# Three loads issued from ScalarE's queue, and small matmuls in TensorE's first waits

## The chip, the cores and the metric

The kernel runs on all 8 cores of one Trainium2 chip, as one program per core with its own four batches. The time is device microseconds of the slowest core. Inside a core, TensorE (PE) multiplies matrices into PSUM, VectorE (DVE), ScalarE (ACT) and GpSimd (POOL) work elementwise, and DMA engines move data between HBM and SBUF on commands that an engine's queue issues. SyncE (SP) only issues such commands.

## The reference

One cross-attention block with a second, small attention through four "context attention" tokens:

```python
enc, ca = ctx[:, :124, :], ctx[:, 124:, :]          # x: 32x128x320, ctx: 32x128x192
query, keyt, valt = x @ Wq, enc @ Wk, enc @ Wv
hs = mha(query, keyt, valt)                          # 8 heads of 40
ca_q1 = einsum('btc,th->bch', ca, Wq_ca)[:, indices, :]
ca_hs1 = mha(ca_q1, x, x)
ca_q2 = ca_hs1 @ Wq
ca_hs2 = mha(ca_q2, ca @ Wk_ca, ca @ Wv_ca)
out = (hs + ca_hs2) @ Wout + b_out + x
```

Each core has four of the 32 batches. All is float32; the kernel reaches that precision by splitting operands into a high and a low part and adding up the products of the parts.

## The kernel before

Every engine has one program written out by hand, in which the order of the code is the order of the work; engines wait for each other on named semaphores.

**Loads.** All loads are issued by SP, in the order in which they are first needed: `xT[0]` (the first batch's input, transposed), the three 128-row chunks of `wq` (L334 to L336), `cT[0]` (the first context block, for two batches), `wk`, small constants, two loads of context rows (behind a wait for a memset), `wv`, then `caT`, `wkca` and `wvca`, the next inputs, `wqT`, `wout`, the second context block `cT[1]`, and the rest.

**Start of ScalarE.** ACT first loads its function table (L860), then rounds what lands: `x_h` from `xT[0]`, `wq_h` chunk by chunk, `c_h` from `cT[0]`, `wk_h` in two halves, all by the helper at L792. Then come the copies of the first queries to SBUF (`m_parts`, `q_nat`), `wv_h`, and the copies of keys and queries. DVE makes the low parts: `x_l`, `wq_l` (L992), `c_l`, `wk_l` (L1171).

**Start of TensorE.** L710 issues 8 matmuls of 512 columns on a zeroed tile, whose result nobody reads. Then `project_first_queries` makes queries of batch 0 in three chunks, each as soon as its `wq` chunk is rounded (L489, L492, L494). `project_keys` makes keys of two batches in two halves of ten matmuls of 256 columns (L517 to L521); the first half waits for `wk_split`. Between the halves four transposes of the queries run (L528). Then the first scores (`scores_B`, L570) wait for `m_stacked`, which DVE makes from the transposed queries; `last_rows` (L540) waits for `caT`, `wkca` and `wvca`; `project_values` (L464) waits for `wv_split`; and so on through the four batches, with TensorE hardly ever waiting again.

Of the kernel before, what the change touches and what calls it, by code (L numbers as in the profile page):

```python
# [18 lines left out]

CORES = 8  # L20
WARM_UP = 8
B_ALL, S, H, CAD, T, HEADS = 32, 128, 320, 192, 4, 8
B = B_ALL // CORES
D = H // HEADS
# [5 lines left out]
NX, NC = 3, 2  # L30
# [267 lines left out]
def xattn_kernel(nc, x, xT, cT, c_rows, caT, wq, wk, wv, wkca, wvca, wqT, wout, bias, const, out, vw_parts):  # L298
# [3 lines left out]
    with ctx:  # L302
        m = tensors(nc, ctx)
        s = semaphores(nc, ctx)
# [26 lines left out]
        @block.sync  # L331
        def _(sp):

            sp.dma_start(m.xT[:, 0, :, :], xT[0]).then_inc(s.xT_loaded[0], 16)  # L334
            for k in range(NX):
                sp.dma_start(m.wq[:, k, :], wq[:, k, :]).then_inc(s.wq_loaded[k], 16)  # L336
            sp.dma_start(m.cT[:, 0, :, :], cT[0]).then_inc(s.cT_loaded[0], 16)
            sp.dma_start(m.wk[:, :, :], wk).then_inc(s.wk_loaded, 16)
            sp.dma_start(m.const[:, :], const).then_inc(s.const_loaded, 16)
            sp.wait_ge(s.c_zeroed, 1)  # L340
            for slot in range(2):
                at = SLOT * slot + D
                sp.dma_start(m.c_raw[at:at + NM * T, :, :], c_rows).then_inc(s.c_loaded, 16)
            sp.dma_start(m.wv[:, :, :], wv).then_inc(s.wv_loaded, 16)
            for t, src in ((m.caT, caT), (m.wkca, wkca), (m.wvca, wvca)):
                sp.dma_start(t[:], src).then_inc(s.ca_loaded, 16)
            sp.dma_start(m.xT[:, 1, :, :], xT[1]).then_inc(s.xT_loaded[1], 16)
            sp.dma_start(m.x[:, 0, :, :], x[0]).then_inc(s.x_loaded[0], 16)
            sp.dma_start(m.wqT[:, :, :], wqT).then_inc(s.wqT_loaded, 16)
            sp.dma_start(m.wout[:, :, :], wout).then_inc(s.wout_loaded, 16)  # L350
            sp.dma_start(m.cT[:, 1, :, :], cT[1]).then_inc(s.cT_loaded[1], 16)
            sp.dma_start(m.bias[:, :], bias).then_inc(s.bias_loaded, 16)
            sp.dma_start(m.x[:, 1, :, :], x[1]).then_inc(s.x_loaded[1], 16)
            for b in range(2, B):
                sp.dma_start(m.xT[:, b, :, :], xT[b]).then_inc(s.xT_loaded[b], 16)
                sp.dma_start(m.x[:, b, :, :], x[b]).then_inc(s.x_loaded[b], 16)


            sp.wait_ge(s.vw_rounded, 1)
            sp.dma_start(vw_parts[0], m.vw_h[:, :].bitcast(f32)).then_inc(s.vw_stored, 16)  # L360
            sp.wait_ge(s.vw_split, 1)
            sp.dma_start(vw_parts[1], m.vw_l[:, :].bitcast(f32)).then_inc(s.vw_stored, 16)
            sp.wait_ge(s.vw_stored, 32)
            for n, part in enumerate(V2_PARTS):
                sp.dma_start(m.vw[n * HT:(n + 1) * HT, :, :].bitcast(f32),
                             vw_parts[part].rearrange("(b r) d -> r b d", b=B)).then_inc(s.vw_placed, 16)

            for b in range(B):
                sp.wait_ge(s.y_added, b + 1)
                sp.dma_start(out[b], m.y[:, b, :]).then_inc(s.stored, 16)  # L370
            sp.wait_ge(s.stored, 16 * B)
# [86 lines left out]
        def _(pe):  # L458
            mm = nc.tensor.matmul
# [10 lines left out]
            def project_queries(b, chunks):  # L470
# [7 lines left out]
                if NX - 1 in chunks:  # L478
                    last.then_inc(s.qm_made, 1)

            def project_first_queries():

                pe.wait_ge(s.x_rounded, 1)
                pe.wait_ge(s.wq_zeroed, 1)
                for k in range(NX):
                    pe.wait_ge(s.wq_rounded, k + 1)
                    if k == NX - 1:
                        pe.wait_ge(s.x_split, 1)
                    mm(m.r0[:, 0:H + HT], m.x_h[:, 0, k, :], m.wq_h[:, k, :], start=(k == 0), stop=False)  # L489
                    if k < NX - 1:  # L490
                        pe.wait_ge(s.x_low, 1)
                        mm(m.r0[:, 0:H + HT], m.x_l[:, 0, k, :], m.wq_h[:, k, :], start=False, stop=False)  # L492
                    pe.wait_ge(s.wq_split, k + 1)
                    last = mm(m.r0[:, 0:H + HT], m.x_h[:, 0, k, :], m.wq_l[:, k, :], start=False, stop=(k == NX - 1))  # L494
                last.then_inc(s.qm_made, 1)

            def project_values(b):
# [208 lines left out]


            pe.wait_ge(s.warm_zeroed, 1)
            for _ in range(WARM_UP):
                mm(m.s_bank[0][:, :], m.warm[:, :], m.warm[:, 0:1].to_broadcast([128, 512]), start=True, stop=True)  # L710

            project_first_queries()
            pe.wait_ge(s.wk_zeroed, 4)
            pe.wait_ge(s.wk_split, 2)
            project_keys(0, 0, m.t_bank[0])
# [74 lines left out]
        def _(act):  # L790
# [58 lines left out]
            def exp_A(b, u):  # L849
# [5 lines left out]
                nc.scalar.activation(m.p_hi[0:SE, u, :, :], blocks(m.t_bank[u], SE, PAIRS), ACT.Exp  # L855
                                     ).then_inc(s.p_hi_made, 1)


            act.wait_ge(s.p3_zeroed, 1)
            nc.scalar.activation(m.p3[:, 0:1], m.p3[:, 0:1], ACT.Exp).then_inc(s.table_loaded, 1)  # L860
# [512 lines left out]
```

## Time and profile before

| | |
|---|---|
| time, median of 3 runs | 76.65 us (76.49 to 77.18) |
| span of the profiled core (slowest of 8) | 74.6 us (all cores 73.3 to 74.6) |
| the profiled execution's own time | not given; the median lies 2.05 us above the span |
| TensorE busy | 67.0 us, 90% of the span |
| ScalarE, VectorE, GpSimd busy | 41.3, 51.0, 26.6 us |
| chain that ended last | TensorE 75%, DMA 10%, VectorE 5% |

The span is the time from the first instruction to the last on one core; what lies around it is launch and end. The profile's first part gives busy time by engine, the chain that ended last says which work set the end, and the timeline gives each instruction with the idle time before it and what ended that.

### The profile page before, as it was taken

Reading aid. Unit: us, or ns where it says so; the run is one execution under the profiler, and the core shown is the slowest. Engines: PE = TensorE matmul, PEld = TensorE weight load, DVE = VectorE, ACT = ScalarE, POOL = GpSimd, SP = SyncE. Lnnn points to the kernel's source line nnn. Section 1 sums busy time; section 2 is a strip of 40 time slices with the busy share of each in tenths; the row PEclk is TensorE's granted clock in tenths of the full one; section 3 lists DMA queues with packets and bytes.
Section 4 is the critical chain, followed back from the end, with each engine's and each line's share of the span. In section 5 each row is a group of like instructions: output and inputs, shape, how many; then the busy total and the mean of one; then the engine's idle time right before and its main releaser. Section 6 shows DMA issues by size and latency. Waiting matters only on the chain.

```text
span 74.6 us, 1743 instructions; the slowest of 8 cores (73.3 to 74.6 us)
## 1 busy us (share of the span) xinstructions
PE 67.0 (90%) x629; PEld 54.3 (73%) x629; DVE 51.0 (68%) x142; ACT 41.3 (55%) x98; POOL 26.6 (36%) x45
## 2 busy tenths in 40 slices
PE   4955846999999999999999999999999999998950
PEld 1303516998897899977977998987798998795730
DVE  3051559288499968318997951999883989979860
ACT  6332357735067809994457992636895438941400
POOL 5991000003229500188462089057047059200000
PEclk9999999999999999999999999999999999999998
DMA  0958999999992000004243002000000200000013
GB/s 3 249 89 194 319 233 234 336 360 301 251 352 101 4 0 0 0 0 174 55 113 110 0 0 97 0 0 0 0 0 9 88 4 0 0 9 0 0 43 133
DMA packets 4448, 7.20 MB, mean 97 GB/s; under 512 B 744, under 2 KB 2920, under 8 KB 4440
## 3 DMA queue, kind: packets, MB, share of 16 engines
q1 hardware_dynamic: 4440, 7.09, 33.1%
q8 instruction: 5, 0.08, 0.5%
q14 instruction: 3, 0.02, 0.1%
HBM read 6.11 MB, written 0.98 MB: 95 GB/s over the span
## 4 chain that ended last, share of the span: by engine, by line
PE 75%; DMA 10%; DVE 5%; SPq 3%; ACT 1%; issue 1%
DMA wk<-in_wk 10%; PE s_bank L631 7%; PE b_bank L550 6%; PE r L464 6%; PE b_bank L601 6%; PE t_bank L640 5%; PE a_bank L656 4%; PE b_bank L609 4%; PE r L465 4%; PE r L528 4%; PE r L467 2%; PE a_bank L561 2%; PE t_bank L588 2%; PE a_bank L540 2%; PE s_bank L570 2%; SPq L336 2%
## 5 line engine op out<-in xcount | busy, mean ns | idle before, releaser
L436 POOL TENSOR_TENSOR p_lo<-pA,p_hi 124x512 f16<-124x512 f32 x6 | 7.0, 1163 | 12.8 <-ACT p_hi L855 12.1
L1044 DVE TENSOR_REDUCE maxB<-s_bank 128x4 f32<-128x512 f32 x8 | 5.3, 686 | 2.0 <-PE s_bank L570 1.8
L410 POOL TENSOR_TENSOR x_l<-xT,x_h 128x256 fp32r<-128x256 f32 x3 | 2.2, 730 | 12.2 <-ACT x_h L792 12.0
L1044 DVE TENSOR_REDUCE maxA<-s_bank 128x4 f32<-128x496 f32 x8 | 5.3, 667 | 1.1 <-PE s_bank L631 1.0
L631 PE MATMUL s_bank<-kT,qT 64*128 64x124 f32 x64 | 5.7, 284 | 0.0
L1077 DVE TENSOR_TENSOR shift<-s_bank,maxA 128x496 f32<-128x496 f32 x8 | 5.4, 671 | 0.0
L847 ACT ACTIVATE pB<-t_bank 128x512 f32<-128x512 f32 x8 | 4.3, 593 | 1.6 <-PE t_bank L588 1.6
L1025 DVE SCALAR_TENSOR_TENSOR m_st<-r,const 128x512 bf16<-128x512 f32 x4 | 3.0, 752 | 3.0 <-PE r L528 3.0
L631 PEld LDWEIGHTS s_bank<-kT,qT 64*128 64x128 f32 x64 | 4.8, 187 | 0.3 <-issue 0.2
L852 ACT ACTIVATE pA<-t_bank 124x512 f32<-124x512 f32 x8 | 4.8, 597 | 0.3 <-PE t_bank L640 0.3
L420 POOL TENSOR_TENSOR v_res<-v_nat,v_hi 124x320 f32<-124x320 f32 x4 | 3.1, 771 | 5.1 <-ACT v_nat L792 5.0
L640 PE MATMUL t_bank<-ident,shift 128*124 128x128 f32 x32 | 4.9, 276 | 0.0
L855 ACT ACTIVATE p_hi<-t_bank 124x512 f16<-124x512 f32 x8 | 4.8, 600 | 0.0
L710 PE MATMUL s_bank<-warm 128*128 128x512 bf16 x8 | 3.6, 631 | 1.0 <-DVE warm L974 1.0
L601 PE MATMUL b_bank<-pB,x 128*64 128x128 f32 x64 | 4.4, 279 | 0.0
L656 PE MATMUL a_bank<-v_hi,p_hi 124*128 124x41 bf16 x32 | 4.4, 182 | 0.0
L656 PE MATMUL a_bank<-v_mid,p_lo 124*128 124x41 bf16 x32 | 4.3, 181 | 0.0
L656 PE MATMUL a_bank<-v_hi,p_lo 124*128 124x41 bf16 x32 | 4.3, 180 | 0.0
L656 PE MATMUL a_bank<-v_lo,p_hi 124*128 124x41 bf16 x32 | 4.3, 180 | 0.0
L656 PE MATMUL a_bank<-v_mid,p_hi 124*128 124x41 bf16 x32 | 4.3, 181 | 0.0
L423 POOL TENSOR_TENSOR v_lo<-v_res,v_mid 124x320 bf16<-124x320 f32 x4 | 3.3, 825 | 2.8 <-ACT v_mid L792 2.8
L550 PE MATMUL b_bank<-k2blk,wqT 128*128 128x128 f32 (+1 forms) x24 | 4.3, 308 | 0.0
(191 smaller groups left out, 217.1 us busy)
## 6 DMA issues: line engine op xcount, KB each, us to landing
x<-in_x SPq DMA_DIRECT2D x4, 256.0 KB, 10.5
xT<-in_xT SPq DMA_DIRECT2D x4, 192.0 KB, 9.0
wqT<-in_wqT SPq DMA_DIRECT2D x1, 768.0 KB, 9.3
out<-y SPq DMA_DIRECT2D x4, 160.0 KB, 1.8
wq<-in_wq SPq DMA_DIRECT2D x3, 176.0 KB, 5.3
cT<-in_cT SPq DMA_DIRECT2D x2, 256.0 KB, 8.8
wout<-in_wout SPq DMA_DIRECT2D x1, 480.0 KB, 10.2
vw<-vw_parts SPq DMA_DIRECT2D x3, 160.0 KB, 3.7
```

The costliest lines, as they stand in the source:

```text
L436: g.tensor_tensor(m.p_lo[0:SE, u, :, :], m.pA[0:SE, u, :, :], m.p_hi[0:SE, u, :, :], ALU.subtract).then_inc(s.p_split, 1)
L464: mm(dst, act_h(k), w_h[:, k, :], start=(k == 0), stop=False)
L550: last = mm(m.b_bank[:, ch * 128:(ch + 1) * 128], m.wqT[chunk_rows(j), j, ch * 128:(ch + 1) * 128], m.k2blk[chunk_rows(j), j, :], start=(j ...
L601: last = mm(m.b_bank[slot_rows(u), ch * S:(ch + 1) * S], m.x[:, b, 2 * ch + u, :], m.pB[:, u, ch, :], start=True, stop=True)
L631: last = mm(m.s_bank[u][:, ch * SE:(ch + 1) * SE], m.qT[slot_rows(u), b % 2, ch, :], m.kT[slot_rows(u), b // 2, ch, at:at + SE], start=Tru ...
L640: last = nc.tensor.transpose(m.t_bank[u][0:SE, ch * S:(ch + 1) * S], m.shift[:, u, ch, :], m.ident[:, :])
L656: last = mm(m.a_bank[:, h * (D + 1):(h + 1) * (D + 1)], p[0:SE, u, ch, :], val[0:SE, b % 2, h, :], start=(n == 0), stop=(n == len(pairs) - 1))
L847: nc.scalar.activation(m.pB[:, u, :, :], blocks(m.t_bank[u], S, PAIRS), ACT.Exp).then_inc(s.expB_made, 1)
L852: nc.scalar.activation(m.pA[0:SE, u, :, :], blocks(m.t_bank[u], SE, PAIRS), ACT.Exp).then_inc(s.expA_made, 1)
L855: nc.scalar.activation(m.p_hi[0:SE, u, :, :], blocks(m.t_bank[u], SE, PAIRS), ACT.Exp).then_inc(s.p_hi_made, 1)
L1044: v.tensor_reduce(dst, scores, AX.X, ALU.max).then_inc(sem, 1)
L1077: v.tensor_tensor(m.shift[:, u, :, :], scores_of_A(u), over(m.maxA[:, u, :], SE), ALU.subtract).then_inc(s.shifted, 1)
```

## The change

Two things are changed. First, the loads of `cT[0]`, `wk` and `wv` leave SP's queue and are issued by ScalarE as its first instructions, ahead of the table load. Second, the 8 warm-up matmuls of 512 columns become 20 of 256, and the same small matmul (on the zeroed tile, result not read) is put 4 times behind the first chunk of `wq`, 2 times behind the second, and 6 times ahead of the first keys.

```diff
-WARM_UP = 8
+WARM_UP, WARM_COLS = 20, 256
+WARM_BEFORE_CHUNK, WARM_BEFORE_KEYS = (4, 2), 6
...
-            sp.dma_start(m.cT[:, 0, :, :], cT[0]).then_inc(s.cT_loaded[0], 16)
-            sp.dma_start(m.wk[:, :, :], wk).then_inc(s.wk_loaded, 16)
             sp.dma_start(m.const[:, :], const).then_inc(s.const_loaded, 16)
...
-            sp.dma_start(m.wv[:, :, :], wv).then_inc(s.wv_loaded, 16)
...
+            def keep_warm(n):
+                for _ in range(n):
+                    mm(m.s_bank[0][:, 0:WARM_COLS], m.warm[:, :], m.warm[:, 0:1].to_broadcast([128, WARM_COLS]),
+                       start=True, stop=True)
...
+                    if k < NX - 1:
+                        keep_warm(WARM_BEFORE_CHUNK[k])
...
-            for _ in range(WARM_UP):
-                mm(m.s_bank[0][:, :], m.warm[:, :], m.warm[:, 0:1].to_broadcast([128, 512]), start=True, stop=True)
-
+            keep_warm(WARM_UP)
             project_first_queries()
+            keep_warm(WARM_BEFORE_KEYS)
             pe.wait_ge(s.wk_zeroed, 4)
...
+            act.dma_start(m.cT[:, 0, :, :], cT[0]).then_inc(s.cT_loaded[0], 16)
+            act.dma_start(m.wk[:, :, :], wk).then_inc(s.wk_loaded, 16)
+            act.dma_start(m.wv[:, :, :], wv).then_inc(s.wv_loaded, 16)
 
             act.wait_ge(s.p3_zeroed, 1)
```

TensorE's start, from the warm-up to the first keys (`r` is the PSUM bank of the queries, `t_bank` that of the keys). Before:

```order
L710 MATMUL s_bank<-warm 128x512 x8
L489 MATMUL r<-wq_h,x_h 128x352
L492 MATMUL r<-wq_h,x_l 128x352
L494 MATMUL r<-wq_l,x_h 128x352
L489 MATMUL r<-wq_h,x_h 128x352
L492 MATMUL r<-wq_h,x_l 128x352
L494 MATMUL r<-wq_l,x_h 128x352
L489 MATMUL r<-wq_h,x_h 128x352
L494 MATMUL r<-wq_l,x_h 128x352
L517 MATMUL t_bank<-c_h,wk_h 128x256
```

And with the change:

```order
L481 MATMUL s_bank<-warm 128x256 x20
L492 MATMUL r<-wq_h,x_h 128x352
L495 MATMUL r<-wq_h,x_l 128x352
L497 MATMUL r<-wq_l,x_h 128x352
L481 MATMUL s_bank<-warm 128x256 x4
L492 MATMUL r<-wq_h,x_h 128x352
L495 MATMUL r<-wq_h,x_l 128x352
L497 MATMUL r<-wq_l,x_h 128x352
L481 MATMUL s_bank<-warm 128x256 x2
L492 MATMUL r<-wq_h,x_h 128x352
L497 MATMUL r<-wq_l,x_h 128x352
L481 MATMUL s_bank<-warm 128x256 x6
L522 MATMUL t_bank<-c_h,wk_h 128x256
```

The real work keeps its order; the fillers stand behind each chunk of the queries, ahead of the wait of the next.

ScalarE's start with the change, and SP's behind it; before, ScalarE began at the table load, and SP had the three loads in its own row.

```order
L863 DMA cT<-in_cT 128x512
L864 DMA wk<-in_wk 128x640
L865 DMA wv<-in_wv 128x640
L868 ACT_TABLE_LOAD
L868 ACTIVATE p<-p 128x1
```

```order
L335 DMA xT<-in_xT 128x384
L337 DMA wq<-in_wq 128x352 x3
L338 DMA const<-in_const 128x33
L342 DMA c_raw<-in_c_rows 24x512
L342 DMA c_raw<-in_c_rows 24x512
L344 DMA caT<-in_caT 96x32
L344 DMA wkca<-in_wkca 96x640
L344 DMA wvca<-in_wvca 96x640
```

So the two queues issue side by side, and everything that SP issues behind `wq` moves up.

## Rows read from the trace of the kernel before

**Rows 1.** The page: span, shares of the chain that ended last

```profile
span 74.6 us, 1743 instructions; the slowest of 8 cores (73.3 to 74.6 us)
...
PE 75%; DMA 10%; DVE 5%; SPq 3%; ACT 1%; issue 1%
```

**Rows 2.** Chain of waits of core 7: start, length, what

```profile
3.06 7.55 DMA wk<-in_wk
...
11.78 0.55 PE t_bank L517
...
13.83 0.21 PE t_bank L520
...
14.25 0.85 PE r L528 x4
...
16.17 0.12 PE t_bank L517
...
16.77 0.32 PE s_bank L570 x2
...
30.48 0.59 PE r L528 x4
```

**Rows 3.** Timeline of TensorE, core 7: start, length, line, work, idle before

```profile
0.99 3.60 PE L710 MATMUL s_bank<-warm 128*128 128x512 bf16 x8 [0.99 <-DVE warm L974]
5.48 0.63 PE L489 MATMUL r<-wq_h,x_h 128*128 128x352 f32 x1 [0.90 <-ACT wq_h L792]
...
7.55 0.66 PE L489 MATMUL r<-wq_h,x_h 128*128 128x352 f32 x1 [0.85 <-ACT wq_h L792]
...
11.78 0.55 PE L517 MATMUL t_bank<-c_h,wk_h 128*128 128x256 f32 x1 [1.65 <-DVE wk_l L1171]
...
27.68 0.60 PE L640 MATMUL t_bank<-ident,shift 128*124 128x128 f32 x4
28.03 0.36 PE L517 MATMUL r<-c_h,wk_h 128*128 128x256 f32 x1
```

**Rows 4.** Core 2, stretches: sixth value PEclk, the granted clock

```profile
4.00:6.00 2.00, 1.38 (x5) 0.48 (x3) 1.13 (x3) 0.56 (x2) 1.77 (x4) 1.00 0.59 107
...
8.00:10.00 2.00, 1.06 (x2) 0.42 (x2) 1.14 (x3) 1.27 (x3) 0.00 (x0) 0.50 0.99 275
```

**Rows 5.** Core 2, timeline of TensorE: second query chunk, first scores

```profile
6.49 0.43 PE L489 MATMUL r<-wq_h,x_h 128*128 128x352 f32 x1 [0.64 <-ACT wq_h L792]
...
15.43 0.39 PE L570 MATMUL s_bank<-m_st,c_st 64*128 64x512 bf16 x2
```

**Rows 6.** Timeline of ScalarE, core 7

```profile
0.73 1.28 ACT L860 ACT_TABLE_LOAD   x1 [0.73 <-PEq L1366]
...
8.37 0.50 ACT L792 ACTIVATE wq_h<-wq 128x352 fp32r<-128x352 f32 x1 [0.88 <-DMA wq<-in_wq]
9.12 0.63 ACT L792 ACTIVATE c_h<-cT 128x512 fp32r<-128x512 f32 x1 [0.26 <-DMA cT<-in_cT]
10.63 0.83 ACT L792 ACTIVATE wk_h<-wk 128x320 fp32r<-128x320 f32 x2 [0.87 <-DMA wk<-in_wk]
...
12.41 0.36 ACT L792 ACTIVATE q_nat<-m_parts 128x192 f32<-128x192 bf16 x1
...
24.73 1.07 ACT L847 ACTIVATE pB<-t_bank 128x512 f32<-128x512 f32 x2
```

**Rows 7.** Stretches of core 7; last columns: granted clock, DMA share, GB/s

```profile
2.00:2.50 0.50, 0.50 (x3) 0.15 (x1) 0.00 (x0) 0.22 (x2) 0.50 (x2) 1.00 0.90 304
...
4.00:4.50 0.50, 0.50 (x2) 0.00 (x0) 0.47 (x2) 0.00 (x0) 0.43 (x2) 1.00 0.14 31
```

**Rows 8.** DMA issues of core 7: size of each, us from issue to landing

```profile
wvca<-in_wvca SPq DMA_DIRECT2D x1, 240.0 KB, 7.9
```

**Rows 9.** Timeline of SP, core 7: issue of wvca; and of DVE: first stacked keys

```profile
7.29 0.57 SPq L346 DMA_DIRECT2D wvca<-in_wvca  x1
15.15 0.75 DVE L1025 SCALAR_TENSOR_TENSOR m_st<-r,const 128x512 bf16<-128x512 f32 x1 [1.60 <-PE r L528]
```

## The prediction

> **What bounds the kernel now.** I read the page first: the chain that ended last lies for 75% on TensorE and for 10% on a DMA [rows 1]. The chain in order of time shows where: it runs through the load of `wk`, issued at 3.06 and landed 7.55 us later, at 10.61, and from 11.78 on it is TensorE nearly without a break [rows 2]. So two things count: when the keys can start, and how fast TensorE goes from there. What is saved ahead of a point that TensorE reaches without waiting moves everything behind it.
>
> The speed is the second thing to see. A key matmul of 256 columns takes 0.21 us of the chain at 13.83 and 0.12 us at 16.17 [rows 2]. 256 columns in 0.21 us is the 1.2 GHz level, in 0.12 us about the 2.4 GHz level. Core 7's column for the granted clock says 1.00 even at 2.00 and 4.00 [rows 7], so for this core I read the level from the pace. What came before the rise is 4.4 us of work without a hole, from 11.78 to 16.17. What came before that is holes: TensorE idled 0.90 us ahead of the first query chunk, 0.85 us ahead of the second, and 1.65 us ahead of the keys [rows 3]. Core 2 shows the same from the other side: a granted clock of 1.00 from 4 to 6 us and 0.50 from 8 to 10 [rows 4], with a query matmul at 0.43 us [rows 5] where core 7 needs 0.66 [rows 3]. It had risen behind the warm-up and fell in the holes between the chunks, and its keys ran at 1.2 GHz again.
>
> **The warm-up and the fillers: their price.** The warm-up has 20 × 256 = 5,120 columns against 4,096. At the pace of 0.21 us for 256 that is 4.2 us, from 0.99 to 5.2; the first chunk starts at 5.48 [rows 3], so it costs nothing on core 7. Where the chunk comes 0.3 us sooner it waits as much, and the next chunk's wait takes it up. The 4 fillers take 0.84 us at most (0.85 us of idle stand there), the 2 fillers 0.42, and the 6 ahead of the keys 1.26 us against 1.65 us of idle [rows 3]. All lie under waits for the DMAs; if that cover went (keys ready over a microsecond sooner), the six would cost up to 1.3 us at the low level and 0.7 at the high one. I book nothing.
>
> **The clock: the gain.** Between 11.78 and the first scores at 16.77 [rows 2] there are 20 key matmuls and four transposes; 15 key matmuls run at the low level. At the high level 14 of them save 0.21 − 0.12 = 0.09 us each, 1.26 us. The first, 0.55 us with its pipeline fill, would take 0.36 as the same work does at 28.03 [rows 3]: 0.19. The transposes take 0.85 us for four, and 0.59 at 30.48 [rows 2]: 0.26. Together 1.7 us. Between those, two other engines must keep up. ScalarE finishes the placed queries at 12.77 [rows 6], and the faster first half would end at 11.78 + 0.36 + 9 × 0.12 = 13.2, so the transposes still don't wait. VectorE's stacking takes 0.75 us [rows 9] behind them: 13.2 + 0.59 + 0.75 = 14.6, while the second half ends at 13.2 + 0.59 + 1.2 = 15.0. The bounds of this term are 0 (the clock stays as it was) and 1.7.
>
> **The loads: what the second queue does.** No row shows two queues at work, so I bound it. `cT[0]` and `wk` (576 KB) are issued nearly 2 us sooner. If nothing else moved, ScalarE's idle times of 0.26 us ahead of `c_h` and 0.87 us ahead of `wk_h` [rows 6] would vanish and the keys would start 1.1 us sooner. But the last chunk of `wq` stands ahead of both in ScalarE's order. It was rounded at 8.37 [rows 6], behind 720 KB (`xT[0]` and `wq`), while 576 KB more had landed by 10.61 [rows 2], at 257 KB per us. If the queues share equally, up to 720 KB of ScalarE's loads go ahead of it: all 576, and 144 of `wv`. It then lands at 10.61 + 144/257 = 11.2, which is 2.8 us late. At the other end it is not late at all: the DMA engines were busy for only 0.14 of the time from 4.0 to 4.5, moving 31 GB/s against 304 at 2.0 to 2.5 [rows 7], and a second queue could use that. So the start of the keys moves by −1.1 to +1.7 us. Neither end is nearer in the rows: I take the middle, +0.3.
>
> The Trainium skill speaks against this part of the change. Its page "DMA: Bandwidth & Descriptors", section "Issuing engines are not separate DMA queues", says that commands from several engines run on the same 16 DMA engines and interleave, so that only issue time is saved. By that rule the move is towards +1.7, and the sum would be 76.65 − 1.7 + 1.7, no change; the idle stretch in [rows 7] is what speaks against it, and no row here shows two queues.
>
> **Other moved work.** ScalarE issues three commands first; at no more than 0.57 us each [rows 9] its table load of 1.28 us [rows 6] and what follows end by 4.0, ahead of the first `wq` chunk, which TensorE gets at 5.48. Nothing. SP issues `wvca` about three commands sooner; before, it landed at 7.29 + 7.9 = 15.2 [rows 8, 9]. The matmuls that need it stand behind the first scores, which would end at about 15.4 + 0.3. Nothing, with 0.5 us to spare; what is late next, if the keys come sooner still, is this load. Further on, ScalarE starts the exponentials at 24.73 [rows 6], a time set by the second context block's load and not by TensorE, and TensorE's transposes at 27.68 [rows 3] need the first of the two, done at about 25.3. So at most about 2.4 us of shift can pass this point; 1.4 can.
>
> **The sum.** −1.7 + 0.3 = −1.4 us. The median of 76.65 stands for the profiled execution, whose own time isn't given (its span is 74.6, the rest 2.05). Forecast: **75.2 us**.
>
> **The rivals.**
> 1. *The gap is filled.* The second queue uses the idle DMA time, `wq` is not late, and the clock is up: −1.7 − 1.1 = −2.8, held to −2.4 by the exponentials: 74.2. For it: [rows 7]. Against it: the engines were at 0.90 of busy time just before.
> 2. *The clock is not kept.* The fillers run twice as fast once the clock is up, so 4 of them cover 0.5 us, and the holes are still there on a core or two of the eight; one is enough, as the slowest core counts. Core 2 fell with the chunks 1.5 us apart. Keys at the low level, start at +0.3: 76.9; with part of it warm 76.2. I take 76.6.
> 3. *The queries are late, the clock is up.* Equal sharing gives +1.7 against −1.7: 76.6.
> 4. *The slower side: equal sharing and a low clock.* The late chunks of `wq` widen the very holes that the fillers should cover, so that the clock falls as in core 2. The price is +1.7: 78.3. The point from which it decides: each 0.1 us by which the last `wq` chunk lands past 8.37 + 1.1 = 9.5 costs 0.1 us, and with a low clock the kernel is slower by over 1% from a landing at 10.3.
>
> **How the numbers follow.** Forecast case 0.44, rival 1 0.13, rival 2 0.25, rival 3 0.09, rival 4 0.09. A range of 74.0 to 77.3 holds the forecast, rivals 1, 2 and 3; it leaves out rival 4 and a bit at either end. A change of 1% (0.77 us) is about what can be told from none. Faster by over 1%: nearly all of the forecast case, rival 1 and a little of rival 2, 0.57. Within 1%: most of rivals 2 and 3, 0.27. Slower: rival 4 and the bad end of rival 2, 0.16.
>
> **What would show it.** In the changed kernel: key matmuls that start 0.12 us apart from the first on, on every core; the rounding of the last `wq` chunk at 9.5 to 10, not 8.4; the keys' start at 12.1 (between 10.7 and 13.5); no idle row of TensorE ahead of `last_rows`; first scores at about 15.4 instead of 16.8; and from there the same distances to the end as before. The forecast is wrong if any core's granted clock shows 0.50 while its keys run, if the last `wq` chunk lands near 8.4 or near 11.2, or if a wait of TensorE appears behind the scores that gives the gain back.

## The result: 78.0 us, slower by 1.3%

The changed kernel took 77.97 us (median of 4 runs, 77.65 to 78.89), the kernel before 76.64 us beside it. The ratio is 1.0132, with a 95% interval of 1.0067 to 1.0196. Timed again with later experiments it was 78.43 against 76.85 us, ratio 1.0178 (1.0113 to 1.0243). The forecast of 75.2 us had the wrong sign, and the range of 74.0 to 77.3 did not hold the time. A ratio leaves out executions more than 1.5% above the kernel's fastest; where such executions belong to the kernel itself, every time is listed.

The page of the changed kernel, slowest core 0, its span, two of its DMA queues and the chain that ended last:

```profile
span 76.0 us, 1791 instructions; the slowest of 8 cores (74.3 to 76.0 us)
...
q1 hardware_dynamic: 4008, 6.18, 26.7%
q10 hardware_dynamic: 432, 0.92, 4.4%
...
PE 76%; DMA 12%; DVE 4%; SPq 2%; ACT 1%; issue 1%
DMA wq<-in_wq 12%; PE s_bank L636 7%; PE b_bank L555 6%; PE r L462 6%; PE b_bank L606 5%; PE t_bank L645 5%; PE a_bank L661 4%; PE b_bank L614 4%; PE r L463 3%; PE r L533 3%; PE r L465 2%; PE a_bank L566 2%; PE t_bank L593 2%; PE a_bank L54
```

The span grew by 1.4 us against [rows 1]. The DMA in the chain is no longer the load of `wk` but that of `wq`: what ScalarE got sooner wasn't what it had to wait for. The chain in order of time on the same core (start, length, what):

```profile
2.12 8.81 DMA wq<-in_wq
10.93 0.02 issue
10.95 0.51 ACT wq_h L796
11.46 0.04 issue
11.50 0.66 PE r L492
12.16 0.55 PE r L497
12.71 1.31 PE s_bank L481 x6
14.02 0.21 PE t_bank L522
```

The last chunk of `wq` landed at 10.93 us; it was rounded at 8.37 before [rows 6]. Its two matmuls, then the six fillers at the low pace of 0.21 us, stand behind it, and the keys follow. The timelines of ScalarE and TensorE on this core show where the lateness begins (start, length, line, work, idle before):

```profile
5.46 0.52 ACT L796 ACTIVATE x_h<-xT 128x384 fp32r<-128x384 f32 x1 [1.82 <-DMA xT<-in_xT]
7.21 0.50 ACT L796 ACTIVATE wq_h<-wq 128x352 fp32r<-128x352 f32 x1 [1.23 <-DMA wq<-in_wq]
...
11.36 0.61 ACT L796 ACTIVATE c_h<-cT 128x512 fp32r<-128x512 f32 x1
11.88 0.81 ACT L796 ACTIVATE wk_h<-wk 128x320 fp32r<-128x320 f32 x2
```

```profile
0.99 4.45 PE L481 MATMUL s_bank<-warm 128*128 128x256 bf16 x20 [0.99 <-DVE warm L982]
7.85 0.63 PE L492 MATMUL r<-wq_h,x_h 128*128 128x352 f32 x1 [2.41 <-ACT wq_h L796]
...
13.67 0.56 PE L522 MATMUL t_bank<-c_h,wk_h 128*128 128x256 f32 x1
...
18.06 0.39 PE L575 MATMUL s_bank<-m_st,c_st 64*128 64x512 bf16 x2
```

Against [rows 3, 6], the context and `wk` are rounded without a wait: they had landed at 5.5 and 7.8 us. The first query chunk starts at 7.85 instead of 5.48, behind a hole of 2.41 us instead of 0.90. The keys start 1.9 us later (13.67 against 11.78) and the first scores 1.4 us later (18.06 against 16.70 in TensorE's timeline). On this core, as on core 7 before, the column of the granted clock says 1.00 at low paces too, so the level is again read from the pace: keys 0.21 us apart from 13.67 to 15.95. From the first scores to the end it is 57.9 us in both (74.6 − 16.70 and 76.0 − 18.06), so the whole loss is made in the first 18 us. On the mean of the eight cores the last `wq` chunk is rounded at 11.15 against 7.98 us, the keys start at 13.84 against 11.47 and the first scores at 17.24 against 16.18.

### The profile page after: what moved, and what is told of

It reads as the page before. It is cut to its first block, busy times and chain, and to the rows that moved or that the text cites. A ratio compares the mean times of both kernels' runs of the same rounds, so it can differ in the third digit from the quotient of the medians.

```text
span 76.0 us, 1791 instructions; the slowest of 8 cores (74.3 to 76.0 us)
## 1 busy us (share of the span) xinstructions
PE 69.3 (91%) x653; PEld 57.1 (75%) x653; DVE 50.5 (66%) x142; ACT 41.0 (54%) x98; POOL 26.5 (35%) x45
## 4 chain that ended last, share of the span: by engine, by line
PE 76%; DMA 12%; DVE 4%; SPq 2%; ACT 1%; issue 1%
DMA wq<-in_wq 12%; PE s_bank L636 7%; PE b_bank L555 6%; PE r L462 6%; PE b_bank L606 5%; PE t_bank L645 5%; PE a_bank L661 4%; PE b_bank L614 4%; PE r L463 3%; PE r L533 3%; PE r L465 2%; PE a_bank L566 2%; PE t_bank L593 2%; PE a_bank L545 2%; PE s_bank L481 2%; PE s_bank L575 2%
## 5 line engine op out<-in xcount | busy, mean ns | idle before, releaser
L481 PE MATMUL s_bank<-warm 128*128 128x256 bf16 x32 | 7.7, 422 | 1.0 <-DVE warm L982 1.0
L481 PEld LDWEIGHTS s_bank<-warm 128*128 128x128 bf16 x32 | 4.3, 148 | 3.1 <-DVE warm L982 1.0
L492 PE MATMUL r<-wq_h,x_h 128*128 128x352 f32 x3 | 1.9, 645 | 2.6 <-ACT wq_h L796 2.6
```

The source lines that it names most:

```text
L481: mm(m.s_bank[0][:, 0:WARM_COLS], m.warm[:, :], m.warm[:, 0:1].to_broadcast([128, WARM_COLS]), start=True, stop=True)
```

## Experiments

### The two halves of the change, and other orders

The first four: the fillers alone, the loads alone, a split of the loads in order of need, and more fillers.

```diff
 # e1_fillers_only: the changed kernel, with the loads as before
-            act.dma_start(m.cT[:, 0, :, :], cT[0]).then_inc(s.cT_loaded[0], 16)
-            act.dma_start(m.wk[:, :, :], wk).then_inc(s.wk_loaded, 16)
-            act.dma_start(m.wv[:, :, :], wv).then_inc(s.wv_loaded, 16)
+            sp.dma_start(...)   # the same three, at their old places
```

> The warm-up of 20 x 256 and the fillers (4, 2, 6) alone; all loads stay in SP's queue in the old order. Theory (the loads' order made the change slow; the last wq chunk was rounded at 10.95 us on core 0 instead of 8.37): the keys start at 11.0 to 12.0 us as before, some cores are at 2.4 GHz in them, and the time is 75.2 to 76.3 us. Rival (the fillers themselves cost, as six of them stood ahead of the keys for 1.3 us on core 0 of the changed kernel): 77.0 us or more, keys at 12.5 or later.

Seven executions took 74.86, 75.93, 76.39, 82.37, 82.38, 82.61 and 82.77 us, the kernel before 76.96 (11 runs). So the fillers give 0.6 to 2.1 us in three executions, and in the four others something takes 6 us or more, of which more below. The rival, a cost of the fillers ahead of the keys, did not show: seven of the eight cores in the profile started their keys between 10.90 and 11.61 us and one at 11.99, where the kernel before starts them between 10.73 and 12.03.

```diff
 # e2_loads_only: the kernel before, with
-            sp.dma_start(...)   # cT[0], wk, wv
+            act.dma_start(m.cT[:, 0, :, :], cT[0]).then_inc(s.cT_loaded[0], 16)
+            act.dma_start(m.wk[:, :, :], wk).then_inc(s.wk_loaded, 16)
+            act.dma_start(m.wv[:, :, :], wv).then_inc(s.wv_loaded, 16)
```

> cT[0], wk and wv issued by ScalarE first, with the old warm-up of 8 x 512 and no fillers. Theory (loads): the last wq chunk is rounded at 10.8 to 11.7 us, the keys start at 12.7 to 13.5 us and run at 1.2 GHz, first scores at 17.5 to 18.5 us, time 77.3 to 78.5 us. Rival (fillers): 76.4 to 76.9 us, as before.

79.92 us against 76.96, ratio 1.0404 (1.0353 to 1.0454), worse than I had expected: the last `wq` chunk was rounded at 10.92 to 13.02 us on the cores and the keys started at 13.53 to 15.63, past my ranges. TensorE's timeline of core 1, one of its slower cores at 77.8 us:

```profile
10.24 0.63 PE L486 MATMUL r<-wq_h,x_h 128*128 128x352 f32 x1 [5.66 <-ACT wq_h L789]
...
15.63 0.55 PE L514 MATMUL t_bank<-c_h,wk_h 128*128 128x256 f32 x1 [0.85 <-DVE wk_l L1171]
```

The first chunk comes behind 5.66 us of idle, the keys start at 15.63. The loads alone cost 3.0 us, and the fillers gave about 1.5 us of it back in the changed kernel (78.43 in its second timing; 2 us by its first). They were timed apart, e2 and the second timing on different chips, each beside the kernel before, so this difference is good to some tenths.

```diff
 # e3_two_queues_in_order: the kernel before, with
+            for k in (0, 2):
+                act.dma_start(m.wq[:, k, :], wq[:, k, :]).then_inc(s.wq_loaded[k], 16)
+            act.dma_start(m.wk[:, :, :], wk).then_inc(s.wk_loaded, 16)
 # SP: xT[0], wq chunk 1, cT[0] and the rest
```

> Old warm-up, no fillers; the loads go over two queues, but in the order of need: SP issues xT[0], wq chunk 1, cT[0] and the rest, ScalarE issues wq chunks 0 and 2 and wk. If a second queue can use the DMA engines' idle time at 3.5 to 5 us, the last wq chunk is rounded at 7.0 to 7.8 us, wk at 9.5 and the time is 75.4 to 76.0 us. If two queues only share (my theory), the roundings come within 0.5 us of the old times (8.4 and 10.6) and the time is 76.3 to 77.0 us.

77.12 us against 76.96, ratio 1.0027 (0.9984 to 1.007): no change. On core 1 the last `wq` chunk was rounded at 7.21 us and `wk` at 9.89, where the kernel before has 7.75 and 9.78 on that core. On the mean of the cores the last `wq` chunk came 0.8 us sooner (7.2 against 8.0), but the context was rounded at 9.4 against 9.1 us, and the keys started at 11.67 against 11.47. So what the second queue brought sooner is not what the keys waited for. In this order it does not hurt, and gains nothing.

```diff
 # e4_more_fillers: e1_fillers_only with
+WARM_UP, WARM_COLS = 24, 256
+WARM_BEFORE_CHUNK, WARM_BEFORE_KEYS = (6, 4), 10
```

> Loads in the old order, warm-up of 24 x 256 and fillers (6, 4, 10). If the clock stays at 2.4 GHz from the warm-up on: keys at 0.12 us from the first on all cores, first scores near 15.2 us, time 74.9 to 75.5 us. Rival: with a low clock the ten fillers take 2.1 us where 1.65 us are idle, the keys start at 12.3 or later and the time is that of e1_fillers_only or up to 0.8 us more.

75.84, 77.10, 80.59, 81.52, 82.61 and 82.68 us. The spans and mean granted clocks of its cores in the profile:

```profile
core 1: 73.0 us, clock 1.000
core 2: 79.7 us, clock 0.893
core 3: 72.6 us, clock 1.000
```

Seven of eight cores end at 72.0 to 73.0 us, some 2 us ahead of [rows 1]: here the keys run 0.12 us apart on every core from the first on, and the first scores come at 13.8 to 15.0 us, sooner than the 15.2 I had expected. Core 2 pays 7 us for something else.

### The fall behind the first scores

In `e1_fillers_only` core 3 ended at 80.6 us and the others between 71.9 and 74.5. Its TensorE timeline, and two of its stretches (sixth value: granted clock):

```profile
14.56 0.39 PE L578 MATMUL s_bank<-m_st,c_st 64*128 64x512 bf16 x2
15.50 1.40 PE L548 MATMUL a_bank<-caT,wkca 96*128 96x16 f32 x12 [0.55 <-DMA wvca<-in_wvca]
...
17.97 2.07 PE L639 MATMUL s_bank<-kT,qT 64*128 64x124 f32 x16
...
22.91 7.35 PE L558 MATMUL b_bank<-k2blk,wqT 128*128 128x128 f32 x23
```

```profile
14.00:16.00 2.00, 1.45 (x13) 1.01 (x11) 2.00 (x5) 1.91 (x5) 0.00 (x0) 1.00 0.97 344
16.00:18.00 2.00, 2.00 (x17) 1.60 (x16) 1.71 (x6) 0.28 (x1) 1.18 (x2) 0.86 1.03 340
18.00:20.00 2.00, 2.00 (x18) 1.78 (x18) 0.00 (x0) 0.00 (x0) 0.00 (x0) 0.50 0.99 287
...
32.00:34.00 2.00, 2.00 (x10) 1.93 (x10) 0.56 (x2) 0.82 (x3) 0.00 (x0) 0.50 0.00 0
```

First scores at 14.56, then 0.55 us of waiting for `wvca`, which is now late, then 12 tiny matmuls of 16 columns. The granted clock falls to 0.50 between 16 and 18 us and is still there from 32 to 34, though the profile shows TensorE busy all the time; the 23 matmuls on `wqT` that this stretch shows take 7.35 us (all 24 take 7.56), where 24 take 4.30 on the cores beside it. The level is back at 1.00 from 36 us. Cores 2 and 5 of the same profile waited for `wvca` too (0.46 and 0.53 us) and did not fall. In `e4_more_fillers` the core that fell, core 2, had waited 0.48 us, and two with 0.33 and 0.28 us did not fall. Three experiments took up two causes: the hole, and too little work around it.

```diff
 # e5_fill_before_rows: e1_fillers_only with
                 if b == 0:
+                    keep_warm(5, m.a_bank)
                     last_rows(0, m.wkca, m.a_bank)
```

> e1_fillers_only with five more fillers (256 columns, into a_bank) between the first scores and last_rows, where TensorE waited 0.46 to 0.55 us for wvca on three cores, one of which fell to 0.50 at 17.4 us and ended at 80.6 us. If that hole lets the clock fall: no core near 80 us in any execution, time 74.6 to 75.6 us. Rival (the many small matmuls behind the hole let it fall, whatever stands ahead): executions at 80 to 83 us as often as in e1 (4 of 7), and the calm ones at 75 to 76.4 us.

Twelve executions: eleven between 75.26 and 78.18 us and one at 83.06. The median is 76.56 against 76.94. The ratio of 0.9888 (0.9838 to 0.9938) rests on the four executions up to 76.39 and flatters the kernel. The falls are mostly gone, but neither text came true: there was one fall, and the others are slower than 75.6 but for one. The eleven vary, because some cores still fall in the gap ahead of the keys: cores 0 and 4 of its profile ended at 75.6 and 75.0 us with their keys 0.21 us apart, the other six at 72.1 to 72.9.

```diff
 # e6_rows_loaded_sooner: e1_fillers_only with
             for t, src in ((m.caT, caT), (m.wkca, wkca), (m.wvca, wvca)):
                 sp.dma_start(t[:], src).then_inc(s.ca_loaded, 16)
+            sp.dma_start(m.wv[:, :, :], wv).then_inc(s.wv_loaded, 16)   # moved behind
```

> e1_fillers_only with caT, wkca and wvca issued ahead of wv. The wait for wvca at 15 us goes; wv lands about 492/257 = 1.9 us later, at about 15.1 us. If the wait for wvca caused the falls: none left, 74.6 to 75.6 us. Rival: wv is late next, ScalarE stands at it, TensorE waits 0.5 to 1 us ahead of the values at 16 us, and executions of 80 us and more stay.

Thirteen executions: nine at 76.35 to 77.66 and four at 80.85, 81.94, 82.48 and 82.82 us. In its profile no TensorE wait for `wvca` is left. In its place came the wait that the rival named. ScalarE stands at `wv` for 2.88 us on core 2, so the copy of the queries behind it (`qT`) is late, and TensorE idles 0.79 us ahead of the values (0.38 us on core 1):

```profile
14.57 0.83 ACT L799 ACTIVATE wv_h<-wv 128x320 fp32r<-128x320 f32 x2 [2.88 <-DMA wv<-in_wv]
...
16.51 0.38 PE L465 MATMUL r<-wv_h,c_h 128*124 128x320 f32 x1 [0.79 <-ACT qT L799]
```

So this edit moved the hole by one step and did not take it away. The falls stay (4 of 13 against 4 of 7, too few to tell a difference in number). None of its profiled cores fell, so what stood ahead of those falls isn't seen.

```diff
 # e8_both: e5_fill_before_rows with e6's order of loads
```

> e5 and e6 together: fillers ahead of last_rows, and the loads for last_rows ahead of wv. If holes at 15 us are the cause of the falls and both remove them: 74.6 to 75.6 us in every execution. If a wait for wv takes their place: as e6, with executions of 80 us and more.

Twelve executions between 76.26 and 78.99 us, median 77.57, none above 79, and none as fast as the 74.6 to 75.6 expected. The order of the loads seems to cost, though the intervals overlap a little (ratio 0.9971, 0.9923 to 1.0019, against e5's 0.9888): `wk` was rounded at 10.20 to 11.16 us on the cores, against 9.32 to 11.05 in e5.

### The best of both

```diff
 # e9_more_fillers_and_rows: e4_more_fillers with e5's five fillers ahead of last_rows
 # e10_more_fillers_both: the same with e6's order of loads
```

> Loads in the old order, warm-up of 24 and fillers (6, 4, 10) as in e4, and five fillers ahead of last_rows as in e5. If the two effects are separate (more fillers keep the level up to the keys on all cores; the five keep it past 15 us): every core between 72 and 73.5 us, time 75.0 to 75.6 us, 80 us and more in at most one of ten executions. Rival (falls behind 17 us stay as in e4, four of six): median above 80 us.

> e9 with caT, wkca and wvca issued ahead of wv, as in e8, which had no execution above 79 us in twelve. If wk was slowed there by chance only: 75.0 to 75.8 us and no falls. Rival: as e8, where wk was rounded at 10.2 to 11.2 us: 76.3 to 77.8 us.

> The changed kernel itself, beside the others. Theory (the loads cost about 3 us, as in e2 at 79.9, and the fillers give 2 of them back): 77.6 to 78.3 us, ratio 1.010 to 1.018 to the kernel before, and no executions at 80 to 83 us, as its first scores come at 16.4 us or later, when wvca has landed. Rival (chip to chip differences made e2 slow): both near 77 us.

e9: 75.26 us against 76.85 (five executions at 74.81 to 75.54 and one at 77.04), ratio 0.9785 (0.9726 to 0.9845). e10: 76.13 us (six executions, 75.19 to 79.21), ratio 0.9849 (0.9774 to 0.9923) from the four up to 76.31. The changed kernel beside them: 78.43 us, no execution over 79.05. The spans of e9, all eight of which lie between 72.4 and 73.3, and TensorE's start on the slowest core:

```profile
core 0: 73.2 us, clock 1.000
...
core 5: 73.3 us, clock 0.993
```

```profile
9.69 1.28 PE L485 MATMUL s_bank<-warm 128*128 128x256 bf16 x10
11.47 0.35 PE L526 MATMUL t_bank<-c_h,wk_h 128*128 128x256 f32 x1 [0.50 <-DVE wk_l L1181]
...
12.73 0.60 PE L537 MATMUL r<-ident,q_nat 128*128 128x128 f32 x4
...
14.44 0.39 PE L579 MATMUL s_bank<-m_st,c_st 64*128 64x512 bf16 x2
14.76 0.73 PE L485 MATMUL a_bank<-warm 128*128 128x256 bf16 x5
15.72 1.40 PE L549 MATMUL a_bank<-caT,wkca 96*128 96x16 f32 x12 [0.24 <-DMA wvca<-in_wvca]
```

Ten fillers cover the gap but for 0.50 us; keys and transposes take 2.97 us up to the scores, where [rows 3] and the scores at 16.70 give 4.92; the five fillers stand mostly in the wait for `wvca`. On the other seven cores no wait is left behind them, and they put off `last_rows` by 0.57 us (0.89 us from the first scores instead of 0.32), which is their price. This kernel beats both.

### What two queues do to each other

```diff
 # e7_context_only: the kernel before, with
-            sp.dma_start(m.cT[:, 0, :, :], cT[0]).then_inc(s.cT_loaded[0], 16)
+            act.dma_start(m.cT[:, 0, :, :], cT[0]).then_inc(s.cT_loaded[0], 16)
```

> The kernel before, with cT[0] alone issued by ScalarE (256 KB instead of 896 KB). If the wq chunks are late because the second queue's packets go in between: the last chunk is rounded 0.6 to 1.0 us later than before (mean over cores 8.0, so 8.6 to 9.0), while wk lands as before, and the time moves by less than 0.5 us (76.6 to 77.4). Rival (ScalarE's own issues and the late table load are the cost): xT rounded at 4.0 and more, wq as late as with three loads (11.2), time 78 us and more.

76.79 us against 76.94, ratio 1.0015 (0.9979 to 1.005). On core 1 the last `wq` chunk was rounded at 8.68 us and `wk` at 9.92 (before on that core: 7.75 and 9.78):

```profile
8.68 0.50 ACT L791 ACTIVATE wq_h<-wq 128x352 fp32r<-128x352 f32 x1 [1.54 <-DMA wq<-in_wq]
9.08 0.61 ACT L791 ACTIVATE c_h<-cT 128x512 fp32r<-128x512 f32 x1
9.92 0.83 ACT L791 ACTIVATE wk_h<-wk 128x320 fp32r<-128x320 f32 x2 [0.22 <-DMA wk<-in_wk]
```

With 256 of the 896 KB the delay is 0.93 of 3.90 us on this core, and 0.44 of 3.17 us on the mean of the cores, below the 0.6 to 1.0 that I had expected. It costs nothing, as `wk` still comes last. One issue by ScalarE and a table load later by it are there too; `xT` was rounded at 3.9 to 5.9 us (3.3 to 4.3 before), as the rival had it, but no time followed from it.

```diff
 # e12_queues_swapped: e2_loads_only with the two queues exchanged
+            act.dma_start(m.xT[:, 0, :, :], xT[0]).then_inc(s.xT_loaded[0], 16)
+            for k in range(NX):
+                act.dma_start(m.wq[:, k, :], wq[:, k, :]).then_inc(s.wq_loaded[k], 16)
 # SP: cT[0], wk, wv first, then the rest
```

> As e2_loads_only (old warm-up, no fillers), but with the queues swapped: ScalarE issues xT[0] and the three wq chunks, SP issues cT[0], wk and wv first and then the rest. In the changed kernel ScalarE's queue moved 0.79 MB and SP's 0.59 MB between 2 and 8 us. If the packets' size decides (about 2.1 KB in the one, 1.3 KB in the other, taken in turn): SP's queue now moves the larger part, the last wq chunk is rounded at 10.9 to 12 us again, time 79 to 80.5 us. If ScalarE's queue is served better: wq at 8.5 to 9.5 us, time 76.5 to 77.5 us.

80.41 us against 76.91, ratio 1.0454 (1.0401 to 1.0508). The DMA queues between 2 and 8 us on core 0 (packets, MB, share of 16 engines), first in the changed kernel, where q10 is ScalarE's:

```profile
q10 hardware_dynamic: 372, 0.79, 49.2%
q1 hardware_dynamic: 451, 0.59, 45.5%
```

and with the queues swapped, where q10 carries `xT[0]` and `wq`:

```profile
q1 hardware_dynamic: 397, 0.84, 56.6%
q10 hardware_dynamic: 353, 0.47, 36.8%
```

It isn't ScalarE's queue that is favoured. Whichever carries `cT`, `wk` and `wv` moves the larger part, with packets of 2.1 KB against 1.3 KB, while the numbers of packets are near each other; so it is on all eight cores (0.79 to 0.83 against 0.53 to 0.59 MB, and swapped 0.80 to 0.87 against 0.46 to 0.48). Both queues issued their first load at 0.73 or 0.74 us in both kernels, so a head start does not explain it either. The packet's length was not varied by itself: that it decides fits both rows but is not shown alone. The last `wq` chunk came at 12.00 us on this core.

## Why the prediction was wrong, step by step

**The loads: the step that failed.** I bounded the start of the keys between −1.1 and +1.7 us and took the middle, +0.3. It was +1.9 from one slowest core to the other, and +2.4 on the mean of the eight cores. Both signs of being wrong that I had named for this side came: a last chunk near 11.2 us, and cores at 0.50 while their keys ran. The term has two parts, and both were mis-sized.

The last `wq` chunk was to be 0 to 2.8 us late. It was rounded 2.6 us late on the slowest core (10.95 against 8.37), 3.2 us on the mean, and 3.9 us on core 1 (11.65 against 7.75): the late end, and past it. That end assumed equal bytes, but the shares were 0.79 to 0.59 MB, and not 720 but all 896 KB of ScalarE's loads went ahead of its last byte (the last of them, `wv`, took 8.4 us from its issue at 1.66, so it landed at about 10.1).

The gain behind it was to be 1.1 us, ScalarE's two waits. It was 0.8. From the last chunk's rounding to the keys it took 3.41 us before (8.37 to 11.78) and 2.61 us with the loads moved, because VectorE still makes the low parts of `wq`, `c` and `wk` one after another, a chain that I had not priced. Core 0 of `e2_loads_only` shows it without fillers:

```profile
10.92 0.50 ACT L789 ACTIVATE wq_h<-wq 128x352 fp32r<-128x352 f32 x1 [1.04 <-DMA wq<-in_wq]
...
12.88 0.55 DVE L1171 SCALAR_TENSOR_TENSOR wk_l<-wk,wk_h 128x160 fp32r<-128x160 f32 x2
...
13.53 0.55 PE L514 MATMUL t_bank<-c_h,wk_h 128*128 128x256 f32 x1 [0.85 <-DVE wk_l L1171]
```

Taking the middle was no reading either. The rule of the Trainium skill's page "DMA: Bandwidth & Descriptors" ("Issuing engines are not separate DMA queues"), that commands from several engines interleave on the same DMA engines, pointed to the late end, and the traces agree with 10.95 against 8.37. The section "Queues, rings and completion order" of the same page of the Trainium skill says that an engine takes turns between queues packet by packet. The two pairs of rows above agree with it in that the packets are near in number (372 and 451, 397 and 353), and such turns would favour the queue with the longer packets.

**The idle DMA time (rival 1) was real, small, and went to the wrong queue.** The queues moved 1.38 MB from 2 to 8 us on core 0, and 1.36 MB on the mean of the cores; before, the one queue moved 1.12 MB on core 7, which is the lowest, and 1.21 on the mean. So about 0.15 MB was won. But SP's queue, which carried what was needed first, moved only 0.59 MB of its own. More bytes moved, and the needed ones came later.

**The fillers did not stand in the hole that grew.** They had been counted against holes of 0.90 and 0.85 us [rows 3]. Ahead of the first chunk the hole was now 2.41 to 3.93 us, and no filler stands between the warm-up, which ended by 5.44, and that chunk. Four cores had risen within the warm-up (it took them 3.84 to 4.20 us instead of 4.45) and ran the first chunk at the low pace again, as did three that had not risen. Core 3, one of the four, idled 3.62 us there until 8.73, and its granted clock (sixth value) fell on the way:

```profile
6.00:8.00 2.00, 0.00 (x0) 0.00 (x0) 0.16 (x1) 0.00 (x0) 0.00 (x0) 1.00 0.89 213
8.00:10.00 2.00, 1.27 (x5) 0.98 (x6) 0.53 (x1) 0.60 (x2) 0.00 (x0) 0.51 0.94 273
```

That is the point I had put into rival 4, and its lateness came true: the last chunk landed past 10.3. Its low clock came on cores 0, 3, 4, 5 and 6 for a part of the keys, from one or two of them on core 4 to ten on core 0. Its 78.3 us is near the 77.97 and 78.43 measured, partly by luck: it had +1.7 for the loads and nothing from the clock, where the slowest core had +1.9 and −0.5. The forecast had given it 0.09.

**The clock term was right in kind and size, not in the changed kernel.** From keys to first scores core 5 of e9 needs 2.97 us against 4.92, which is 1.95 against the 1.7 of the forecast. In the changed kernel cores 1, 2 and 7 had risen by the keys and had the whole of it: core 7 needed 2.96 us from 13.47 to 16.43, and ended at 74.4 us. On the mean of the cores it was 1.3 us (4.71 to 3.39). Core 0 needed 4.39, and as the slowest core counts, the term gave 0.5 us and not 1.7. So the measured sum is +1.9 − 0.5 = +1.4: 78.0 us, where the forecast has +0.3 − 1.7 = −1.4.

**Moved work.** ScalarE's later table load cost nothing, as said: on core 0 it ended at 3.4 us, and `x_h` waited for its load until 5.46. The load of `wvca` "with 0.5 us to spare" was not late in the changed kernel, whose scores came at 16.4 or later; in e1, with scores at 14.56, it was, and I had named it as what is late next. The cap by the exponentials at 2.4 us did not show: core 4 of e1 had its first scores at 14.01 and ended at 71.9 us, both 2.7 us ahead of core 7 before.

**The six fillers stood in the chain and cost next to nothing.** I had booked nothing for them under 1.65 us of idle. They took 1.31 us of the chain on core 0. That is not their price: without them, in e2, TensorE idled 0.85 us at the same place and started the keys 2.61 us behind the rounding of the last chunk on every core. With them it was 2.61 us on the cores at the high pace and 2.72 on core 0 (10.95 to 13.67), so they cost it 0.1 us.

**What stays open.** Falls behind the first scores came in 12 of 26 executions of the three kernels with fillers up to the keys but none behind the scores (e1, e4, e6: over 80 us), and in 1 of 36 of those with five there (e5, e8, e9, e10). Two of the three, e1 and e4, ran on another chip than the rest; on the same chip it is 4 of 13 (e6) against 1 of 36. So the five fillers very likely matter. What starts the fall is not shown. The wait for `wvca` stood ahead of the two falls that a profile caught, but four cores with such a wait (0.28 to 0.53 us) did not fall, and the profile of e6, which fell in 4 of 13 executions, has no such wait, but a hole of its own a little later. The profiles of the kernels without fillers, which never fell, have no TensorE wait between the first scores and 24 us on any core, which fits the hole as a cause and does not prove it. The tiny matmuls alone don't do it, as they stand in every kernel here; whether the fall needs them behind the hole wasn't tried.

## What to carry to other kernels

A second DMA queue is above all a second order. Here about an eighth more bytes moved between 2 and 8 us, but everything on it competed at once with the first item of the other, and the queue with the longer packets got the larger part. Put loads on it only if they are needed at the same time as what the first queue carries, and read from the trace which load the engines wait for last. Fillers pay where they cover the holes that are there after the change, on every core: count them against the holes that the change makes and not those of the kernel before, and look at what stands behind the point that now comes sooner.

## What the runs showed of the hardware beyond that

A core can fall back to 0.50 granted clock while the profile shows TensorE busy without a hole, and stay there: core 3 of e1 from about 17 us to 34, at a cost of some 8 us against its neighbours (80.6 against 71.9 to 74.5). It had waited 0.55 us about 2 us earlier and then run matmuls of 16 columns. The kernels without any fillers never showed it in 101 executions (the kernel before 71, e2, e3 and e12 6 each, e7 12; first scores at 15.4 us or later in their profiles), nor did the changed kernel in 10 (16.4 or later). Kernels with fillers up to the keys, which mostly come to that place at 13.8 to 15.0 us, did in nearly half. They differ from the others in coming sooner, in having been at the high level longer and in the waits that they then meet; only fillers ahead of `last_rows` were tried against it. A saving of 2 us at the start can so make room for a loss of 8, and the median of few runs hides or shows it by chance.
